# A graph network on one core: x1 + bg2 is stored by the first node pass and loaded by the last stage

## The chip, the cores and the metric

The kernel is written in Bass and runs on one NeuronCore of a Trainium2 chip. The metric is the device time of one execution in microseconds (us). The core has a TensorE (PE, matrix products, with its weight loads PEld), a VectorE (DVE), a ScalarE (ACT), a GpSimd (POOL) and a SyncE (SP), and 16 DMA engines between HBM and the on-chip memories. Each engine works through its own instructions in order and waits on semaphores for the others.

## The reference

Two graph layers over 50,000 nodes of 256 features and 12,500 edges, each followed by a residual and a LayerNorm. The change touches the first and the last lines of this:

```
x1  = layernorm(x + sage2(relu(sage1(x))))            # L0: two SAGE layers, 256 -> 512 -> 256
msg = relu(x1[src] + edge_emb);  aggr = segment_sum(msg, dst)
h   = (x1 + aggr) @ W_g1.T + b_g1
hn  = layernorm(h) * ln_g + ln_b
out = layernorm(x1 + relu(hn) @ W_g2.T + b_g2)
```

Every matrix product in the node passes is made of three products of fp32r halves (high by high, high by low, low by high), so that it has the precision of fp32.

## The kernel before

The program has six parts that run one after the other, with a barrier between two: `setup` (weights are loaded and split), `edge0` and `edge1` (sums over edges for the two SAGE layers), `dense1` (the first node pass: makes x1 for all nodes and stores it in `x1_tab`), `edge2` (messages of the second layer, `agg_tab`), and `dense2` (the last stage, which gives the output).

Both node passes work on groups of 512 nodes (`GROUP`, 98 groups, `NG`), four nodes to a partition (`J` = 4). An engine's work on one group is cut into stages. `pipelined` writes them into that engine's program by hand: step i of an engine holds each of its stages once, and the stage with lag L treats group i - L. The first and last steps are written out, the middle is a loop whose turn has `TURN[0]` steps: four in `dense1` and in the edge parts, eight in `dense2` (`tools(nc, ctx, "f_", 8)`). In a loop the values that semaphore waits are compared with are computed in registers (rows REGISTER_ALU or ISA).

`dense2`, per step: TensorE makes `o_rows(0)` (two of the four row blocks of hidden @ W_g2, in `psO`), `turn_hn` (eight transposes into `psN`), `o_rows(1)`, `u_rows(0)` (rows of (x1 + aggr) @ W_g1, in `psU`), `turn_y` (sixteen transposes that also add x1 and the gathered `ag`, in `psY`) and `u_rows(1)`. Each row block opens with a product that only brings in the bias: `two_rows`, a matrix with two rows of ones, times `bias2[n]`, which holds the high half of the bias in its first row and the low half in the second; b_g1 goes this way into `psU`, b_g2 into `psO`. VectorE's step holds, in this order, `total_o(0)` (psO plus x1 into `os`), the statistics of `us`, first half, `y_lo_` (the low half of yT, from psY), the statistics of `us`, second half, `total_o(1)`, the statistics of `os`, both variances, and `h_lo_`. ScalarE's step: `norm("o")`, `y_hi_`, `keep_u(0)` and `keep_u(1)` (psU into `us`), `norm("u")`, `h_hi_`, the output's store. GpSimd's step: the power -1/2 of the variances, `root("o")` and `root("u")`, and four indirect gathers from `agg_tab`. SyncE loads x1 (a ring of eight buffers, since x1 is kept for the residual) and the slots.

What matters most in the code is the product with the bias and the wait ahead of `u_rows`:

```python
pe.wait_ge(hi, upto(k, u))
pe.wait_ge(lo, upto(k, u))                      # u_rows: y_hi and y_lo
pe.wait_ge(summed[n], upto(k, u, 1, 2, half + 1))
for j in (2 * half, 2 * half + 1):
    pe.matmul(bank[:, j * D:(j + 1) * D], ones2[:], bias2[n][:], start=True, stop=False)
```

`dense1`, per step: TensorE makes `h((0, 1))` (a half of the hidden layer, into `psH`), `z(0)`, `turn_x`, `h((2, 3))`, `z(1)`. VectorE: `relu_lo((0, 1))`, `total(0)`, `x_lo`, `add_x` (the gathered q2 plus x), `relu_lo((2, 3))`, `total(1)`, `variance`. ScalarE makes the high halves, normalizes and stores x1 (`norm`, `store_x1`); GpSimd gathers eight times per group and takes the power.

The profile shortens names: `f_` is dense2, `d_` is dense1, `s_` is setup, x1 shows as `x` and `x_tab`, wg1 and wg2 as `wg`.

Of the kernel before, what the change touches and what calls it, by code (L numbers as in the profile page):

```python
# [161 lines left out]
def build_program(nc, A, out):  # L162
    ctx = ExitStack()
    with ctx:
# [38 lines left out]
        dense2(nc, W, ones2, bias2, cols, ident, minus_half, slot_tab, x1_tab, agg_tab, out)


def setup(nc, A, W, B, ones2, bias2, cols, ident, minus_half, idx_tab, pol_tab, slot_tab, p1_tab, q2_tab,
# [6 lines left out]
    with ctx:  # L213
# [21 lines left out]
        bg = {n: sb(n + "_bg", (P, D)) for n in "uo"}  # L235
# [71 lines left out]
        def _(dve):  # L307
# [34 lines left out]
            for n in "uo":  # L342
# [393 lines left out]
def dense1(nc, A, W, ident, minus_half, slot_tab, p1_tab, q2_tab, x1_tab):  # L736
# [3 lines left out]
    with ctx:  # L740
# [19 lines left out]
        x1_out = S.two("x1_out")  # L760
# [7 lines left out]
        x1_v = x1_tab.rearrange("(g p j) d -> g p (j d)", p=P, j=J)  # L768
# [94 lines left out]
        def _(act):  # L863
# [26 lines left out]
            pipelined(act, NG, [(relu((0, 1)), 1), (norm, 3), (x_hi, 0), (store_x1, 3), (relu((2, 3)), 1)])  # L890
            all_landed(act, x1_out, NG)

        @block.vector
        def _(dve):
# [42 lines left out]
            pipelined(dve, NG, [(relu_lo((0, 1)), 1), (total(0), 2), (x_lo, 0), (add_x, 1), (relu_lo((2, 3)), 1), (total(1), 2),  # L937
# [190 lines left out]
def dense2(nc, W, ones2, bias2, cols, ident, minus_half, slot_tab, x1_tab, agg_tab, out):  # L1128

    ctx = ExitStack()  # L1130
    with ctx:
# [265 lines left out]
```

## Time and profile before

| | |
|---|---|
| median of three runs | 3354.41 us (3348.09 to 3359.18) |
| the profiled execution, its own time | 3352.05 us |
| its span (first to last instruction) | 3350.3 us |
| busy: PE, DVE, ACT, POOL | 3049.2 (91%), 2253.5 (67%), 1674.0 (50%), 2234.1 (67%) us |
| first node pass (dense1) | about 722 to 2086 us |
| last stage (dense2) | about 2340 us to the end |
| HBM read, written | 403.50 MB, 167.49 MB |

Busy time of PE is modelled and overlaps, so a PE that shows as busy may still have room. The profile lists groups of instructions, who waited for whom, the chain of work that ended last, and stretches in order of time. A duration is that of one profiled execution.

### The profile page before, as it was taken

The numbers are of one execution on the slowest core, as the hardware profiler recorded it, in microseconds if no ns is written. First come the engines' busy times: TensorE is split into PE (matmuls) and PEld (weight loads), VectorE is DVE, ScalarE is ACT, GpSimd is POOL, SyncE is SP. The second block draws the span as 40 slices with busy tenths as digits, with TensorE's granted clock in tenths as the row PEclk, the third lists the DMA queues.
The fourth block names the chain that finished last, engine by engine and source line by source line (L and its number), as shares of the span: only waits on it lengthen the run. The fifth ranks groups of instructions, "written<-read, shape, count | busy, mean of one in ns | idle before, by whom it ended". The sixth has DMA issues, their size and how long they took to land. (4 is left out here: it accounts for less than half of the span.)

```text
span 3350.3 us, 71403 instructions
## 1 busy us (share of the span) xinstructions
PE 3049.2 (91%) x22455; PEld 2856.2 (85%) x22455; DVE 2253.5 (67%) x5385; ACT 1674.0 (50%) x2843; POOL 2234.1 (67%) x2266
## 2 busy tenths in 40 slices
PE   2777799979999999999999997887899999999997
PEld 2555799979999999999999997776799999999997
DVE  4878588846666666666666665565477777777776
ACT  0222233323333333333333333444588888888887
POOL 4776688757666666666666663443677777777774
PEclk7999899989999999999999999999899999999999
DMA  4777555557666666766666763555665556555553
GB/s 119 207 206 204 162 183 179 165 164 192 188 189 188 189 188 186 190 188 188 189 188 187 188 188 110 147 165 155 129 169 160 153 159 163 157 165 156 159 159 106
DMA packets 298987, 572.11 MB, mean 171 GB/s; under 512 B 94618, under 2 KB 172832, under 8 KB 298912
## 3 DMA queue, kind: packets, MB, share of 16 engines
q0 software_dynamic: 92512, 257.11, 33.2%
q1 hardware_dynamic: 124864, 147.06, 15.0%
q10 hardware_dynamic: 81536, 167.01, 13.5%
q8 instruction: 39, 0.64, 0.1%
q14 instruction: 36, 0.29, 0.0%
HBM read 403.50 MB, written 167.49 MB: 170 GB/s over the span
## 5 line engine op out<-in xcount | busy, mean ns | idle before, releaser
L875 ACT ACTIVATE d_hT_hi<-d_psH 128x512 fp32r<-128x512 f32 x392 | 234.4, 598 | 723.8 <-PE d_psH L153 723.8
L801 POOL DMA_INDIRECT d_pg<-p_tab,d_slot x392 | 401.1, 1023 | 204.5 <-issue 155.9
L1190 POOL DMA_INDIRECT f_ag<-agg_tab,f_slot x392 | 398.5, 1017 | 168.4 <-issue 154.2
L810 POOL DMA_INDIRECT d_qg<-q_tab,d_slot x392 | 407.9, 1040 | 119.5 <-issue 119.5
L150 PE MATMUL d_psZ<-w2r_hi,d_hT_hi 128*128 128x256 f32 x1568 | 394.0, 283 | 0.0
L151 PE MATMUL d_psZ<-w2r_lo,d_hT_hi 128*128 128x256 f32 x1568 | 393.7, 284 | 0.0
L904 DVE SCALAR_TENSOR_TENSOR d_hT_lo<-d_psH,d_hT_hi 128x512 fp32r<-128x512 f32 x392 | 270.1, 689 | 169.2 <-ACT d_hT_hi L875 169.1
L150 PE MATMUL d_psH<-d_xT_hi,w1r_hi 128*128 128x512 f32 x784 | 343.7, 438 | 0.0
L921 DVE TENSOR_TENSOR d_zs<-d_psZ,d_xb 128x512 f32<-128x512 f32 x196 | 135.6, 692 | 304.8 <-PE d_psZ L153 300.3
L151 PE MATMUL d_psH<-d_xT_lo,w1r_hi 128*128 128x512 f32 x784 | 309.8, 395 | 0.0
L151 PEld LDWEIGHTS d_psZ<-w2r_lo,d_hT_hi 128*128 128x128 f32 x1568 | 296.9, 189 | 8.1
L150 PEld LDWEIGHTS d_psZ<-w2r_hi,d_hT_hi 128*128 128x128 f32 x1568 | 295.9, 189 | 7.4
L1319 DVE TENSOR_TENSOR f_os<-f_psO,f_x 128x512 f32<-128x512 f32 x196 | 133.8, 683 | 193.8 <-PE f_psO L153 182.4
L153 PE MATMUL d_psZ<-w2r_hi,d_hT_lo 128*128 128x256 f32 x1568 | 252.4, 284 | 0.0
L1280 ACT ACTIVATE f_o<-f_os,f_o_shift,f_o_rs 128x256 f32<-128x256 f32 x392 | 203.9, 592 | 89.5 <-POOL f_o_shift L1202 89.5
L153 PE MATMUL d_psH<-d_xT_hi,w1r_lo 128*128 128x512 f32 x784 | 243.8, 392 | 0.0
L159 PE MATMUL d_psH<-ident,d_pg 128*128 128x128 f32 x1568 | 236.1, 273 | 7.0 <-DMA d_pg<-p_tab,d_slot 6.5
L1200 POOL TENSOR_TENSOR f_u_rs<-f_u_ve,minus_half 128x4 f32<-128x4 f32 x98 | 180.8, 1845 | 89.2 <-DVE f_u_ve L1343 89.2
L159 PEld LDWEIGHTS d_psH<-ident,d_pg 128*128 128x128 f32 x1568 | 190.1, 141 | 33.5 <-DMA d_pg<-p_tab,d_slot 6.9
L153 PEld LDWEIGHTS d_psZ<-w2r_hi,d_hT_lo 128*128 128x128 f32 x1568 | 214.8, 189 | 0.0
L882 ACT ACTIVATE d_x<-d_zs,d_shift,d_rs 128x256 f32<-128x256 f32 x392 | 202.8, 590 | 14.9 <-POOL d_shift L819 14.9
L817 POOL TENSOR_TENSOR d_rs<-d_ve,minus_half 128x4 f32<-128x4 f32 x98 | 102.2, 1043 | 156.0 <-DVE d_ve L935 155.9
(194 smaller groups left out, 9515.4 us busy)
## 6 DMA issues: line engine op xcount, KB each, us to landing
d_x<-in_x SPq DMA_DIRECT2D x98, 512.0 KB
x_tab<-d_x ACTq DMA_DIRECT2D x98, 512.0 KB, 4.1
f_x<-x_tab SPq DMA_DIRECT2D x98, 512.0 KB, 6.1
out_rows<-f_o ACTq DMA_DIRECT2D x98, 512.0 KB, 3.5
p_tab<-e_p ACTq DMA_DIRECT2D x49, 512.0 KB
e_line<-in_dst_line SPq DMA_DIRECT2D x144, 128.5 KB, 4.1
xT_tab<-e_xT ACTq DMA_DIRECT2D x49, 256.0 KB, 4.8
e_x<-xT_tab SPq DMA_DIRECT2D x49, 256.0 KB, 3.8
```

The source lines that it names most:

```text
L150: pe.matmul(ps, left(0, k), right(0, k), start=(fresh and k == 0), stop=False, skip_group_check=skip)
L151: pe.matmul(ps, left(0, k), right(1, k), start=False, stop=False, skip_group_check=skip)
L153: final = pe.matmul(ps, left(1, k), right(0, k), start=False, stop=(k == n_k - 1), skip_group_check=skip)
L159: return pe.matmul(ps, tile, ident, start=fresh, stop=closed, is_transpose=True, skip_group_check=True)
L801: pool.indirect_dma_start(out=pg[u][:, j, :], out_offset=None, in_=p1_tab, in_offset=at(slot[u][:, j:j + 1]), bounds_check=bound, oob_is_e ...
L810: pool.indirect_dma_start(out=qg[u][:, j, :], out_offset=None, in_=q2_tab, in_offset=at(slot[u][:, j:j + 1]), bounds_check=bound, oob_is_e ...
L875: act.activation(hT[0][u][:, m, :], psH[m % 2][:], ACT.Relu).then_inc(h_hi, 1)
L882: final = act.activation(x1[u][:, j, :], zs[u][:, j, :], ACT.Identity, bias=shift[u][:, j:j + 1], scale=rs[u][:, j:j + 1])
L904: dve.scalar_tensor_tensor(out=hT[1][u][:, m, :], in0=psH[m % 2][:], scalar=0.0, in1=fl(hT[0][u][:, m, :]), op0=ALU.max, op1=ALU.subtract) ...
L1190: pool.indirect_dma_start(out=ag[u][:, j, :], out_offset=None, in_=agg_tab, in_offset=at(slot[u][:, j:j + 1]), bounds_check=bound, oob_is_ ...
L1200: pool.tensor_tensor(rs[u][:], ve[u][:], minus_half[:], ALU.pow).then_inc(rooted[n], 1)
L1280: final = act.activation(result[u][:, j, :], total[u][:, j, :], ACT.Identity, bias=shift[u][:, j:j + 1], scale=rs[u][:, j:j + 1])
```

## The change

b_g2 no longer goes into `psO` by a product. The row is kept as it is in fp32 (`bg2_row`, the former setup buffer), and its split into halves in `setup` is gone. In `dense1` VectorE adds it to the finished x1 (`add_bg2`, lag 4, behind `add_x`), ScalarE stores the sum in a new table `x1b_tab` (`store_x1b`, lag 5), and ScalarE's `norm` waits until the sum of two groups earlier is made. In `dense2` SyncE loads x1 into a ring of four buffers, freed by `turn_y`, and the sum into another ring of four (`load_again`, lag 6), which `total_o` adds to psO in place of x1, behind a wait for that load (`res_in`). The loops of `dense2` have turns of four steps. The work for b_g1 stays.

```diff
-            for n in "uo":
+            for n in "u":
                 done(dve.tensor_copy(bg_hi[:], bg[n][:]))
...
         x1 = ring(2, "x1", ROWS)
+        x1b = ring(2, "x1b", ROWS)
...
             def norm(k, u):
                 act.wait_ge(rstd, upto(k, u))
+                act.wait_ge(x1b_ok, upto(k, u, 2))
                 act.wait_ge(x1_out[u], landed(k, u, 1))
...
+            def store_x1b(k, u):
+                act.wait_ge(x1b_ok, upto(k, u))
+                act.dma_start(rows(x1b_v, k, u), flat(x1b[u])).then_inc(x1b_out[u], 16)
+
-            pipelined(act, NG, [(relu((0, 1)), 1), (norm, 3), (x_hi, 0), (store_x1, 3), (relu((2, 3)), 1)])
+            pipelined(act, NG, [(relu((0, 1)), 1), (norm, 3), (x_hi, 0), (store_x1, 3), (store_x1b, 5), (relu((2, 3)), 1)])
             all_landed(act, x1_out, NG)
+            all_landed(act, x1b_out, NG)
...
+            def add_bg2(k, u):
+                dve.wait_ge(normed, upto(k, u))
+                dve.wait_ge(x1b_out[u], landed(k, u, 1))
+                dve.tensor_tensor(x1b[u][:], x1[u][:], bg2[:].unsqueeze(1).to_broadcast((P, J, D)),
+                                  ALU.add).then_inc(x1b_ok, 1)
...
-        sb, ring, ps, S = tools(nc, ctx, "f_", 8)
+        sb, ring, ps, S = tools(nc, ctx, "f_")
...
-        x1 = ring(8, "x1", ROWS)
+        x1 = ring(4, "x1", ROWS)
+        x1b = ring(4, "x1b", ROWS)
...
             def load_x1(k, u):
-                sp.wait_ge(summed["o"], upto(k, u, 8, 2))
+                sp.wait_ge(y_ps, upto(k, u, 4))
                 sp.dma_start(flat(x1[u]), rows(x1_v, k, u)).then_inc(x1_in[u], 16)
 
-            pipelined(sp, NG, [(load_x1, 4), (load_slot, 2)])
+            def load_again(k, u):
+                sp.wait_ge(summed["o"], upto(k, u, 4, 2))
+                sp.dma_start(flat(x1b[u]), rows(x1b_v, k, u)).then_inc(res_in[u], 16)
+
+            pipelined(sp, NG, [(load_slot, 0), (load_x1, 0), (load_again, 6)])
...
-                            pe.matmul(bank[:, j * D:(j + 1) * D], ones2[:], bias2[n][:], start=True, stop=False)
+                            if n == "u":
+                                pe.matmul(bank[:, j * D:(j + 1) * D], ones2[:], bias2[n][:], start=True, stop=False)
                             final = product(pe, bank[:, j * D:(j + 1) * D],
                                             lambda s, c: left[s][u][:, c, j * P:(j + 1) * P],
-                                            lambda s, c: W[weight][s][:, c, :], KD, fresh=False)
+                                            lambda s, c: W[weight][s][:, c, :], KD, fresh=(n == "o"))
...
                     dve.wait_ge(normed["o"], upto(k, u, 2))
+                    dve.wait_ge(res_in[u], landed(k, u, ring=4))
                     dve.wait_ge(row_ps["o"], upto(k, u, 0, 2, half + 1))
                     dve.tensor_tensor(os_[u][:, j:j + 2, :], psO[:].rearrange("p (j d) -> p j d", j=J)[:, j:j + 2, :],
-                                      x1[u][:, j:j + 2, :], ALU.add).then_inc(summed["o"], 1)
+                                      x1b[u][:, j:j + 2, :], ALU.add).then_inc(summed["o"], 1)
```

TensorE, in the loop of `dense2`, at the start of `o_rows(0)`. Before, each of the two row blocks opens with the product of `o_bias`:

```order
L1236 REGISTER_ALU
L1238 MATMUL f_psO<-o_bias,two_rows 128x256
L150 MATMUL f_psO<-wg2_hi,f_hT_hi1 128x256
L151 MATMUL f_psO<-wg2_lo,f_hT_hi1 128x256
L150 MATMUL f_psO<-wg2_hi,f_hT_hi1 128x256
L151 MATMUL f_psO<-wg2_lo,f_hT_hi1 128x256
L153 MATMUL f_psO<-wg2_hi,f_hT_lo1 128x256 x2
L1238 MATMUL f_psO<-o_bias,two_rows 128x256
```

The same place now:

```order
L1257 REGISTER_ALU
L150 MATMUL f_psO<-wg2_hi,f_hT_hi1 128x256
L151 MATMUL f_psO<-wg2_lo,f_hT_hi1 128x256
L150 MATMUL f_psO<-wg2_hi,f_hT_hi1 128x256
L151 MATMUL f_psO<-wg2_lo,f_hT_hi1 128x256
L153 MATMUL f_psO<-wg2_hi,f_hT_lo1 128x256 x2
```

Nothing else moved: `o_rows` has 12 products in place of 14 in each half, and a step has four products less.

VectorE, in the loop of `dense2`, a late step of the turn, at `total_o(0)`; the names in brackets are the semaphores that a row waits for (a freed semaphore keeps an old name: `e0_xT_ok` is `row_ps["o"]`, `e0_slot_put1` and its like are `res_in`). Before, the addition itself carries two waits in four of the eight steps of a turn; in the other four a register row takes the first of them:

```order
L1312 TENSOR_TENSOR f_hT_lo<-f_hf,f_hT_hi 128x1024 [waits e0_xT_ok,e0_rank_ok]
L1319 TENSOR_TENSOR f_os<-f_psO,f_x 128x512 [waits e0_xT_ok,f_normedo]
L1328 REGISTER_ALU
L1330 BN_STATS f_u_st<-f_us 128x6 [waits e0_s_ok]
L1330 BN_STATS f_u_st<-f_us 128x6
L1305 REGISTER_ALU
L1306 TENSOR_TENSOR f_yT_lo<-f_psY,f_yT_hi 128x1024 [waits e0_ones_ok]
```

Now, in every step of the turn, a register row takes the waits for `normed` and for the load:

```order
L1334 TENSOR_TENSOR f_hT_lo<-f_hf,f_hT_hi 128x1024 [waits e0_xT_ok,e0_rank_ok]
L1341 REGISTER_ALU [waits e0_slot_put1,f_normedo]
L1342 TENSOR_TENSOR f_os<-f_psO,f_x1b 128x512 [waits e0_xT_ok]
L1351 REGISTER_ALU
L1353 BN_STATS f_u_st<-f_us 128x6 [waits e0_s_ok]
L1353 BN_STATS f_u_st<-f_us 128x6
L1327 REGISTER_ALU
L1328 TENSOR_TENSOR f_yT_lo<-f_psY,f_yT_hi 128x1024 [waits e0_ones_ok]
```

The work between `total_o(0)` and `y_lo_` kept its order.

VectorE, in the loop of `dense1`, around `add_x` (`d_xb`). Before:

```order
L897 TENSOR_TENSOR d_xT_lo<-d_psT,d_xT_hi 128x1024 [waits e0_p1_out0]
L913 TENSOR_TENSOR d_xb<-d_qg,d_x 128x1024 [waits e0_x_ps,s_small_in,e0_slot_put1]
L903 REGISTER_ALU
L904 SCALAR_TENSOR_TENSOR d_hT_lo<-d_psH,d_hT_hi 128x512 [waits e0_waited]
L903 REGISTER_ALU
```

Now:

```order
L907 TENSOR_TENSOR d_xT_lo<-d_psT,d_xT_hi 128x1024 [waits e0_waited]
L923 TENSOR_TENSOR d_xb<-d_qg,d_x 128x1024 [waits e0_s_hi,s_small_in,e0_slot_put1]
L927 ISA [waits e1_q2_ok]
L928 TENSOR_TENSOR d_x1b<-d_x,bg_row 128x1024 [waits e0_xT_out2]
L913 REGISTER_ALU
L914 SCALAR_TENSOR_TENSOR d_hT_lo<-d_psH,d_hT_hi 128x512 [waits e0_rank_ps]
```

The new addition stands ahead of `relu_lo((2, 3))`, with its waits for the normalized x1 and for the store of two groups earlier.

## Rows read from the trace of the kernel before

**Rows 1.** Stretches: us, PE, PEld, DVE, ACT, POOL busy, clock, DMA share, GB/s.

```profile
1000.00:1500.00 500.00, 500.00 (x3447) 459.74 (x3447) 306.56 (x641) 193.19 (x323) 340.41 (x359) 1.00 0.69 187
2500.00:3000.00 500.00, 484.50 (x4053) 474.58 (x4050) 379.96 (x1211) 440.27 (x761) 374.78 (x405) 1.00 0.58 159
```

**Rows 2.** Waits in 2500 to 3300 us: who, for whom, us, times, longest.

```profile
PE f_psU L1238 <- DVE f_yT_lo L1306: 25.0, 79, 2.4
...
ACT f_o L1280 <- POOL f_o_shift L1202: 75.0, 77, 3.8
...
DVE f_os L1319 <- PE f_psO L153: 156.3, 78, 3.7
```

**Rows 3.** Timeline of dense2, two steps: start, us, engine, line, operation.

```profile
2800.84 0.90 PEld L159 LDWEIGHTS f_psN<-ident,f_hn 128*128 128x128 f32 x8
2801.22 0.69 DVE L1319 TENSOR_TENSOR f_os<-f_psO,f_x 128x512 f32<-128x512 f32 x1 [1.94 <-PE f_psO L153]
...
2810.66 0.90 PEld L159 LDWEIGHTS f_psN<-ident,f_hn 128*128 128x128 f32 x8
2810.97 0.69 DVE L1319 TENSOR_TENSOR f_os<-f_psO,f_x 128x512 f32<-128x512 f32 x1 [1.99 <-PE f_psO L153]
2811.57 0.74 DVE L1330 BATCH_NORM_STATS2 f_u_st<-f_us 128x6 f32<-128x256 f32 x2
2812.23 1.21 DVE L1306 TENSOR_TENSOR f_yT_lo<-f_psY,f_yT_hi 128x1024 fp32r<-128x1024 f32 x1
2813.67 0.19 PEld L1238 LDWEIGHTS f_psU<-u_bias,two_rows 128*128 128x128 f32 x1 [0.41 <-issue]
```

**Rows 4.** The chain that ended last, in order of time: start, us, what.

```profile
2811.80 0.12 PE f_psO L1238
2811.92 0.12 PE f_psO L150
```

**Rows 5.** Timeline of dense2, ScalarE, the same step.

```profile
2807.62 2.08 ACT L1280 ACTIVATE f_o<-f_os,f_o_shift,f_o_rs 128x256 f32<-128x256 f32 x4 [1.10 <-POOL f_o_shift L1202]
...
2810.51 1.06 ACT L1290 ACTIVATE f_us<-f_psU 128x512 f32<-128x512 f32 x2
```

**Rows 6.** Groups of POOL instructions in 2500 to 3300 us: busy, mean ns, idle before.

```profile
L1200 POOL TENSOR_TENSOR f_u_rs<-f_u_ve,minus_half 128x4 f32<-128x4 f32 x81 | 151.6, 1871 | 54.2 <-DVE f_u_ve L1343 54.2
L1200 POOL TENSOR_TENSOR f_o_rs<-f_o_ve,minus_half 128x4 f32<-128x4 f32 x81 | 87.3, 1077 | 1.8
```

**Rows 7.** Timeline of dense2, GpSimd and VectorE, at a late power.

```profile
2608.05 1.22 DVE L1312 TENSOR_TENSOR f_hT_lo<-f_hf,f_hT_hi 128x1024 fp32r<-128x1024 f32 x1
2608.11 2.07 POOL L1200 TENSOR_TENSOR f_o_rs<-f_o_ve,minus_half 128x4 f32<-128x4 f32 x1
```

**Rows 8.** The chain that ended last, `turn_y` of three successive steps.

```profile
2606.13 1.75 PE f_psY L159 x16
...
2618.66 2.79 PE f_psY L159 x16
...
2629.53 1.75 PE f_psY L159 x16
```

**Rows 9.** Timeline of dense1, a step: VectorE, then TensorE.

```profile
1508.74 1.21 DVE L913 TENSOR_TENSOR d_xb<-d_qg,d_x 128x1024 f32<-128x1024 f32 x1
1509.87 0.69 DVE L904 SCALAR_TENSOR_TENSOR d_hT_lo<-d_psH,d_hT_hi 128x512 fp32r<-128x512 f32 x1
...
1512.87 0.60 PE L159 MATMUL d_psH<-ident,d_pg 128*128 128x128 f32 x4
```

**Rows 10.** Timeline, the end of dense1 and the first load behind it.

```profile
2079.26 2.08 ACT L882 ACTIVATE d_x<-d_zs,d_shift,d_rs 128x256 f32<-128x256 f32 x4 [3.67 <-POOL d_shift L819]
...
2086.72 0.35 SPq L993 DMA_DIRECT2D e_raw<-in_edge_t  x1
```

**Rows 11.** Timeline of setup, VectorE: the first split of bg2 and what follows.

```profile
33.73 0.29 DVE L343 CAST s_bg_hi<-s_o_bg 128x256 fp32r<-128x256 f32 x1
...
35.42 0.69 DVE L350 CAST wc_hi<-s_ps_wc 128x512 fp32r<-128x512 f32 x1
```

**Rows 12.** DMA in 800 to 2000 us: queue, packets, MB, share; x1 stores, KB, us.

```profile
q10 hardware_dynamic: 12384, 45.09, 9.7%
...
x_tab<-d_x ACTq DMA_DIRECT2D x86, 512.0 KB, 4.1
```

More of the change, by code:

```diff
@@ L171, in build_program @@
         x1_tab = dram("x1_tab", (NPAD, D))
+        x1b_tab = dram("x1b_tab", (NPAD, D))
         xT_tab = dram("xT_tab", (D, EPAD))
@@ L190, in build_program @@
         ones2 = sb("two_rows", (P, P), F32R)
-        bias2 = {n: sb(n + "_bias", (P, D), F32R) for n in "uo"}
+        bias2 = {n: sb(n + "_bias", (P, D), F32R) for n in "u"}
+        bg2 = sb("bg2_row", (P, D))
         with ExitStack() as edges:
@@ L196, in build_program @@
             inv_deg = edges.enter_context(nc.sbuf_tensor("inv_deg", (P, NT), F32))
-            setup(nc, A, W, B, ones2, bias2, cols, ident, minus_half, idx_tab, pol_tab, slot_tab, p1_tab, q2_tab,
+            setup(nc, A, W, B, ones2, bias2, bg2, cols, ident, minus_half, idx_tab, pol_tab, slot_tab, p1_tab, q2_tab,
                   agg_tab)
@@ L200, in build_program, with setup @@
             edge1(nc, A, W, B, ident, idx_tab, inv_deg, slot_tab, xT_tab, p1_tab, q2_tab)
-        dense1(nc, A, W, ident, minus_half, slot_tab, p1_tab, q2_tab, x1_tab)
+        dense1(nc, A, W, bg2, ident, minus_half, slot_tab, p1_tab, q2_tab, x1_tab, x1b_tab)
         edge2(nc, A, W, cols, ident, idx_tab, pol_tab, x1_tab, agg_tab)
-        dense2(nc, W, ones2, bias2, cols, ident, minus_half, slot_tab, x1_tab, agg_tab, out)
-def setup(nc, A, W, B, ones2, bias2, cols, ident, minus_half, idx_tab, pol_tab, slot_tab, p1_tab, q2_tab,
+        dense2(nc, W, ones2, bias2, cols, ident, minus_half, slot_tab, x1_tab, x1b_tab, agg_tab, out)
+def setup(nc, A, W, B, ones2, bias2, bg2, cols, ident, minus_half, idx_tab, pol_tab, slot_tab, p1_tab, q2_tab,
           agg_tab):
@@ L234, in setup @@
         pol_t = sb("pol_t", (P, P))
-        bg = {n: sb(n + "_bg", (P, D)) for n in "uo"}
+        bg = {"u": sb("bg1", (P, D)), "o": bg2}
         bg_hi = sb("bg_hi", (P, D), F32R)
@@ L759, in dense1 @@
         x_in, slot_in, pg_in, qg_in = (S.ring(n, 4) for n in ("x_in", "slot_in", "pg_in", "qg_in"))
-        x1_out = S.two("x1_out")
+        x1_out, x1b_out = S.two("x1_out"), S.two("x1b_out")
+        x1b_ok = sem("x1b_ok")
         waited, xT_ps, xT_hi, xT_lo, h_ps, h_hi, h_lo = (sem(n) for n in (
@@ L767, in dense1 @@
         x_v = A["x"].rearrange("(g p j) d -> g p (j d)", p=P, j=J)
-        x1_v = x1_tab.rearrange("(g p j) d -> g p (j d)", p=P, j=J)
+        x1_v, x1b_v = (t.rearrange("(g p j) d -> g p (j d)", p=P, j=J) for t in (x1_tab, x1b_tab))
         slot_v = slot_tab.rearrange("(g p j) o -> g p (j o)", p=P, j=J)
@@ L935, in variance @@
                 dve.tensor_scalar(ve[u][:], mv[u][:, :, 1], EPS, None, ALU.add).then_inc(var_ok, 1)
-            pipelined(dve, NG, [(relu_lo((0, 1)), 1), (total(0), 2), (x_lo, 0), (add_x, 1), (relu_lo((2, 3)), 1), (total(1), 2),
+            pipelined(dve, NG, [(relu_lo((0, 1)), 1), (total(0), 2), (x_lo, 0), (add_x, 1), (add_bg2, 4), (relu_lo((2, 3)), 1), (total(1), 2),
                                 (variance, 2)])
@@ L1125, in _, with dense2 @@
             pipelined(dve, NB, [(scan, 4), (keeps, 2), (scaled, 0), (r_lo_, 2), (rp_lo_, 1)])
-def dense2(nc, W, ones2, bias2, cols, ident, minus_half, slot_tab, x1_tab, agg_tab, out):
+def dense2(nc, W, ones2, bias2, cols, ident, minus_half, slot_tab, x1_tab, x1b_tab, agg_tab, out):
     ctx = ExitStack()
     with ctx:
-        sb, ring, ps, S = tools(nc, ctx, "f_", 8)
+        sb, ring, ps, S = tools(nc, ctx, "f_")
         sem = S.sem
@@ L1156, in dense2 @@
         block = ctx.enter_context(nc.Block())
-        x1_v = x1_tab.rearrange("(g p j) d -> g p (j d)", p=P, j=J)
+        x1_v, x1b_v = (t.rearrange("(g p j) d -> g p (j d)", p=P, j=J) for t in (x1_tab, x1b_tab))
         o_v = out.rearrange("(g p j) d -> g p (j d)", p=P, j=J)
```

8 lines of the change are left out of this document (4 added, 4 removed).

## The prediction

> **What bounds the kernel now.** I read the stretches first, then who waits for whom, then the chain that ended last and the timeline of one step. In the first node pass TensorE is busy for all of 500 us [rows 1], and nothing there makes it wait. In the last stage it is busy for 484.5 of 500 us, at a granted clock of 1.00 (2.4 GHz), but ScalarE is busy for 440 of 500 and the waits go in a circle [rows 1, 2]: VectorE waits for `psO` in 78 of some 80 steps (156.3 us, 2.0 us a step), and TensorE waits for `y_lo_` in 79 (25.0 us, 0.32 us a step). So neither engine alone sets the length of a step. The step is a loop of two parts. TensorE ends `o_rows(0)` and goes on with `turn_hn` and `o_rows(1)`; meanwhile VectorE does `total_o(0)`, two statistics and `y_lo_`, and only when that is done may TensorE start `u_rows(0)`. The timeline has it [rows 3]: `turn_hn` starts at 2810.66, VectorE's addition at 2810.97, `y_lo_` ends at 2812.23 + 1.21 = 2813.44, and the weights for `u_rows(0)` are loaded at 2813.67. That is 3.01 us set by VectorE. The rest of the step, `u_rows(0)`, `turn_y`, `u_rows(1)` and `o_rows(0)`, is set by TensorE.
>
> Two steps differ a little. In one VectorE starts 0.38 us behind the start of `turn_hn`, in the next 0.31 us [rows 3]; the first is an addition that carries two waits, the second one whose first wait a register row took over (the order shows both forms, four steps of eight each). The step from 2800.84 to 2810.66 has 9.82 us; one of the other kind is 0.07 us shorter.
>
> **The change, part by part.**
>
> *The products in the last stage.* One product of 256 columns takes 0.12 us of TensorE's time: the chain shows one start at 2811.80 and the next at 2811.92 [rows 4]. Four go from each step, 0.48 us, but only two of them count. The two in `o_rows(1)` lie beside VectorE's 3.01 us; without them TensorE waits 0.24 us longer for `y_lo_`. The two in `o_rows(0)` lie in TensorE's part, and each step gets shorter by 0.24 us. Steps 6 to 97, that is 92, hold both `o_rows` and `turn_y`: 92 x 0.24 = 22.1 us less. The last steps, without `turn_y`, run through powers and normalizations, and I count nothing there. The Trainium skill (TensorE: Matmul & The Clock Gate, "Wait — 56ns, not 53.3ns?") gives the warm distance of two products as N / 2.4 GHz and some 2.5 ns, an estimate of 109 ns for 256 columns, and by it the term would be 184 x 0.109 = 20.1 us. The row shows 0.12 us.
>
> *The waits on the addition.* In the loop of four each `total_o` has its other waits on a register row, as the order shows. Half of the 80 looped steps lose the 0.07 us: 40 x 0.07 = 2.8 us less. The written-out steps carry three waits on the addition where it was two; that is a dozen steps at some 0.07 us, within the rounding. The new step has 9.75 - 0.24 = 9.51 us, against a mean of 9.79 now.
>
> *Turns of four.* Twice as many branches. In the present loop no step is longer at the branch than these 9.82 and 9.75 us, so I price it at nothing.
>
> *Who is late next.* The other circle goes over two steps: VectorE's variances, GpSimd's powers and gathers, ScalarE's `norm("o")`, `y_hi_` and `keep_u(0)`, then VectorE's statistics of `us`. In the step shown the first half of `us` is written at 2810.51 + 1.06 / 2 = 2811.04 and the statistics start at 2811.57 [rows 3, 5]: 0.53 us of room. As this circle covers two steps, shortening a step by 0.27 us takes 0.5 us of the room. It just suffices, so I put 1 us for the steps in which it doesn't. GpSimd itself waits 54.2 / 81 = 0.67 us a step for the variance [rows 6] and keeps 0.4.
>
> *Stalls.* Now and then GpSimd is late, and two steps that should take 19.6 us take 2629.53 - 2606.13 = 23.4 [rows 8]. There are three such places in the last stage, this the worst. With half a microsecond less room each costs some 0.7 us more: 2 us.
>
> *The loads.* SyncE issues one more load of 512 KB a step. The sum for group g is asked for when group g - 4 has been added, four steps (38 us) ahead of its use. The DMA share of 0.58 [rows 1] rises by the price of one transfer: the queue of stores moved 45.09 MB in 9.7% of 1200 us [rows 12], 116 us for 86 stores, 1.35 us each, so 1.35 / 9.5 = 0.14. At about 0.73 I hide it, and count 1.35 us once, where the first four loads of x1 now go out together with the first gathers. `load_slot` and `load_x1` stand behind `load_again` in SyncE's order, both several steps ahead of use.
>
> *The first pass.* VectorE gets one addition of 128x1024, both inputs in SBUF, the shape of `add_x`: 1.21 us [rows 9]. 98 of them are 119 us of work, on an engine that is busy for 307 of 500 us [rows 1]. Queued behind it are `relu_lo((2, 3))` and, for that, TensorE's next `h((0, 1))`. The first low half now starts at 1509.87, right behind `add_x`, and takes 0.69 us; it would end at 1511.77, and TensorE uses it from 1512.87 on [rows 9]. The room is 1.1 us, so the addition is hidden. Its waits are met: x1 of group i - 4 was normalized in ScalarE's step before, and the store that it waits for was issued a step before ((2086 - 722) / 98 = 13.9 us for a step) and lands in 4.1 us [rows 12]. The stores add 1.35 us a step, 1.35 / 13.9 = 0.10 to a DMA share of 0.69 [rows 1, 12]. Bounds for the body: nothing, and 20 us if gathers then come late now and then; I take nothing, as no row shows TensorE waiting for a gather once the pass is under way. The end is longer: the last x1 is finished at 2081.34 and the next part's first load is at 2086.72 [rows 10]; now the addition (1.21) and its store come behind it. With the stores queueing up to one transfer (1.35) that is 1.2 to 2.6 us; I take 2.
>
> *Setup.* Four dependent VectorE instructions go, from 33.73 to 35.42 [rows 11], on the chain that ends the part: 1.7 us less.
>
> *The sum.* Gains 22.1 + 2.8 + 1.7 = 26.6. Losses 1 + 2 + 1.35 + 2 = 6.4. Net 20.2 us less. The profiled execution has 3352.05 us, so 3331.8; the median of the three runs, 3354.41, is 2.4 above it, so I predict 3334 us. With the terms at their ends this case runs from 3326 to 3343.
>
> **The rivals.**
>
> *The circle over GpSimd and ScalarE sets the step.* For it: ScalarE waits for GpSimd 75.0 / 77 = 0.97 us a step [rows 2], and the room of 0.53 us above is all but used up. Against: the step shown is the tightest of four. If turns of four cost it 0.25 us over two steps, the step is 9.65 us and the loop gains 80 x 0.14 = 11.2, not 22 and 2.8; then 3354.4 - 11.2 - 1.7 + 5.4 = 3347.
>
> *Everything counts.* If VectorE's part were not the limit, all four products would: 92 x 0.48 = 44.2 with 2.8 and 1.7, against 6.4: 3312. The 79 waits for `y_lo_` [rows 2] speak against it.
>
> *Slower: a power falls beside `h_lo_`.* The power for `o` takes 1.08 us, the one for `u`, which starts together with VectorE's `h_lo_` (two inputs in SBUF), takes 1.87 [rows 6]; and where the first came late and fell beside `h_lo_` too, it took 2.07 [rows 7]. ScalarE's `norm("o")` waits for it. If this came to stand in every step, the second circle would be 1.0 us longer; less the typical room of 0.6, over two steps, each step would have 9.79 + 0.2 us, and 92 x 0.2 = 18 us more than now: with 1.7 gained in setup and 3.4 lost at the two stage ends, 3374. It decides when GpSimd's step grows by more than the 0.4 us that it keeps. The Trainium skill (SBUF — State Buffer, "Who interferes with whom") has a VectorE instruction with two SBUF inputs contend with a GpSimd instruction that reads SBUF; the two prices of the power agree.
>
> *The first pass gives it back.* If the stores made gathers late (the 20 us above), the result is no change, 3354. If `add_bg2` waited for its store, VectorE, and soon TensorE, would lose it in each of 98 steps, far over 3400; that needs a landing of over 14 us where it is 4.1.
>
> **How the numbers follow.** The sum as it stands has 0.64, the circle over GpSimd 0.15, everything counts 0.04, the power 0.08, given back 0.06, the waiting store 0.03. A measurement of this kernel tells about 0.3% (10 us) from no change. Faster by more than that: nearly all of the first (0.63), the third, and a little of the second (0.03), 0.70. Within it: the rest of the second, the given back, 0.18. Slower 0.12. The range 3325 to 3353 holds the first two cases and the edge of the fourth; 0.2 is left out.
>
> **What would show it.** In the last stage a looped step of 9.51 us in place of 9.82 and 9.75, the same 3.0 us from `turn_hn` to `u_rows(0)`, and TensorE waiting some 0.55 us a step for `y_lo_`. VectorE's additions always 0.31 us behind `turn_hn`. If a wait of VectorE for ScalarE's `us` appears in most steps, the first rival holds. A power for `o` of 2 us in most steps is the slower one. In the first pass TensorE still without a wait, the new addition at 1.2 us and the step unchanged; any wait of TensorE for the gathers, or a step longer by more than 0.02 us, proves me wrong there. VectorE's waits for the new load should not appear.

## The result and the profile after

The changed kernel takes 3338.3 us (median of six runs, 3335.3 to 3345.6), the kernel before in the same comparison 3355.9 us. The ratio is 0.9951 with a 95% interval of 0.9938 to 0.9965, so it is faster by 16 us. The profiled execution has a span of 3336.5 us, 13.8 us less than the 3350.3 of before. The forecast was 20 less.

The stretches, the same two as in [rows 1], with the same columns:

```profile
1000.00:1500.00 500.00, 500.00 (x3447) 459.64 (x3446) 344.32 (x676) 193.43 (x323) 357.87 (x359) 1.00 0.81 225
2500.00:3000.00 500.00, 471.48 (x3925) 461.16 (x3924) 389.06 (x1245) 443.04 (x775) 382.95 (x414) 0.99 0.80 216
```

TensorE is busy for 471.5 of 500 us in the last stage, where it was 484.5: work went, and the idle time grew. The waits in 2500 to 3300 us say where it is idle, answering to [rows 2]:

```profile
DVE f_os L1342 <- PE f_psO L153: 142.7, 79, 4.6
ACT f_o L1302 <- POOL f_o_shift L1223: 81.3, 76, 3.5
PE f_psU L1260 <- DVE f_yT_lo L1328: 43.6, 80, 2.9
DVE f_os L1342 <- ACT f_o L1302: 10.8, 3, 3.6
```

TensorE waits 43.6 / 80 = 0.55 us a step for `y_lo_`, against 0.32 before. The timeline of one step (start, us) answers to [rows 3]:

```profile
2798.53 0.90 PEld L159 LDWEIGHTS f_psN<-ident,f_hn 128*128 128x128 f32 x8
2798.83 0.69 DVE L1342 TENSOR_TENSOR f_os<-f_psO,f_x1b 128x512 f32<-128x512 f32 x1 [1.76 <-PE f_psO L153]
2799.44 0.74 DVE L1353 BATCH_NORM_STATS2 f_u_st<-f_us 128x6 f32<-128x256 f32 x2
2800.10 1.21 DVE L1328 TENSOR_TENSOR f_yT_lo<-f_psY,f_yT_hi 128x1024 fp32r<-128x1024 f32 x1
2801.54 0.19 PEld L1260 LDWEIGHTS f_psU<-u_bias,two_rows 128*128 128x128 f32 x1 [0.65 <-issue]
...
2808.07 0.90 PEld L159 LDWEIGHTS f_psN<-ident,f_hn 128*128 128x128 f32 x8
```

From `turn_hn` to `u_rows(0)` it is 2801.54 - 2798.53 = 3.01 us, as before, and the step is 2808.07 - 2798.53 = 9.54 us. VectorE's addition starts 0.30 us behind `turn_hn`.

Where the 13.8 us come from is read at the borders of the parts, by the first and last products of each (us, before and after):

| | before | after | difference |
|---|---|---|---|
| first product of edge0 (setup ahead of it) | 45.5 | 43.4 | -2.1 |
| edge0 to the first product of dense1 | 652.6 | 655.2 | +2.6 |
| dense1, first to last product | 1377.4 | 1377.1 | -0.3 |
| last product of dense1 to the first of edge2 | 15.5 | 19.3 | +3.8 |
| edge2 and the way to `psY` | 261.5 | 263.3 | +1.7 |
| dense2, first `psY` to last `psO` | 985.9 | 966.4 | -19.5 |
| behind it | 11.9 | 11.8 | 0.0 |

The end of the first pass shows in one row of TensorE, whose bracket is the wait since the last product of dense1, before (15.48, to 2091.00) and now:

```profile
2094.99 0.55 PE L150 MATMUL e_ps_r<-e_rp_hi,we_hi 65*128 65x256 f32 x1 [19.28 <-DVE e_rp_lo L1117]
```

What fills it, on ScalarE, VectorE and SyncE, to be read against [rows 10]:

```profile
2076.18 0.44 ACTq L897 DMA_DIRECT2D x1b_tab<-d_x1b  x1
...
2079.45 2.08 ACT L887 ACTIVATE d_x<-d_zs,d_shift,d_rs 128x256 f32<-128x256 f32 x4 [3.67 <-POOL d_shift L823]
2079.85 1.23 DVE L928 TENSOR_TENSOR d_x1b<-d_x,bg_row 128x1024 f32<-128x1024 f32 x1 [1.80 <-DMA x1b_tab<-d_x1b]
2081.55 0.34 ACTq L893 DMA_DIRECT2D x_tab<-d_x  x1
2081.93 5.26 ACTq L897 DMA_DIRECT2D x1b_tab<-d_x1b  x3
2085.60 1.22 DVE L928 TENSOR_TENSOR d_x1b<-d_x,bg_row 128x1024 f32<-128x1024 f32 x1 [4.53 <-DMA x1b_tab<-d_x1b]
2090.61 0.35 SPq L1009 DMA_DIRECT2D e_raw<-in_edge_t  x1
```

The last x1 is finished at 2081.53, but its sum is made only at 2085.60: `x1b` has two buffers, and VectorE waits for the store of two groups earlier, which stands behind that last `norm` in ScalarE's order. So the rows show the ring of two at the end, and not the addition alone; a ring of four wasn't run.

### The profile page after: what moved, and what is told of

It reads as the page before. It is cut to its first block and busy times, and to the rows that moved or that the text cites. A ratio compares the mean times of both kernels' runs of the same rounds, so it can differ in the third digit from the quotient of the medians.

```text
span 3336.5 us, 72118 instructions
## 1 busy us (share of the span) xinstructions
PE 3008.2 (90%) x22063; PEld 2816.5 (84%) x22063; DVE 2355.9 (71%) x5479; ACT 1665.3 (50%) x2843; POOL 2275.4 (68%) x2266
## 5 line engine op out<-in xcount | busy, mean ns | idle before, releaser
L814 POOL DMA_INDIRECT d_qg<-q_tab,d_slot x392 | 453.2, 1156 | 119.5 <-issue 119.5
L914 DVE SCALAR_TENSOR_TENSOR d_hT_lo<-d_psH,d_hT_hi 128x512 fp32r<-128x512 f32 x392 | 261.0, 685 | 146.0 <-ACT d_hT_hi L879 146.0
L1342 DVE TENSOR_TENSOR f_os<-f_psO,f_x1b 128x512 f32<-128x512 f32 x196 | 133.7, 682 | 177.9 <-PE f_psO L153 164.8
L150 PE MATMUL f_psO<-wg_hi,f_hT_hi 128*128 128x256 f32 x784 | 214.0, 295 | 2.6 <-DVE f_os L1342 2.6
```

The source lines that it names most:

```text
L150: pe.matmul(ps, left(0, k), right(0, k), start=(fresh and k == 0), stop=False, skip_group_check=skip)
L814: pool.indirect_dma_start(out=qg[u][:, j, :], out_offset=None, in_=q2_tab, in_offset=at(slot[u][:, j:j + 1]), bounds_check=bound, oob_is_e ...
L914: dve.scalar_tensor_tensor(out=hT[1][u][:, m, :], in0=psH[m % 2][:], scalar=0.0, in1=fl(hT[0][u][:, m, :]), op0=ALU.max, op1=ALU.subtract) ...
```

## The experiments

Each was timed against the kernel before on the same chip. Kernels of different chips are compared by their ratios. Two numbers per run are used throughout, worked out from the 82 steps of dense2 that follow the first ten, each from one `turn_y` to the next, in the one profiled execution: the **typical step** (mean of those within 0.25 us of their median) and the **excess** of all 82 over it, which is what the stalls cost. Before has 9.78 and 7.0 us, the changed kernel 9.53 and 11.7. The excess differs from execution to execution: the two runs on the first pass below have the same `dense2` as the changed kernel, except for the table that it loads, and have 10.5 and 11.9.

**Which of the four products count?** Two runs of the kernel before, each with one condition, `half == 0` in the first and `half == 1` in the second. Both leave b_g2 out of half of the rows:

```diff
-                            pe.matmul(bank[:, j * D:(j + 1) * D], ones2[:], bias2[n][:], start=True, stop=False)
+                            bare = n == "o" and half == 0
+                            if not bare:
+                                pe.matmul(bank[:, j * D:(j + 1) * D], ones2[:], bias2[n][:], start=True, stop=False)
...
-                                            lambda s, c: W[weight][s][:, c, :], KD, fresh=False)
+                                            lambda s, c: W[weight][s][:, c, :], KD, fresh=bare)
```

> The kernel before without the two products of b_g2 that open the row blocks of o_rows(0); the two of o_rows(1) stay (b_g2 is left out of half of each group's rows). My theory (these two lie in TensorE's part of the step, with nothing beside them): 92 x 0.24 = 22 us less than before, 3334, and a looped step of 9.58 and 9.51 in place of 9.82 and 9.75 us. Rival, the circle over GpSimd and ScalarE binds as soon as the step shrinks: step 9.65, 11 us less, 3345.

> The kernel before without the two products of b_g2 in o_rows(1) alone; those of o_rows(0) stay (b_g2 is left out of the other half of the rows). My theory (VectorE's 3.01 us from turn_hn to u_rows lies beside them): no change, 3354 to 3356, the step still 9.82 and 9.75 us, and TensorE's wait for y_lo_ grows from 0.32 to 0.56 us a step. Rival, every product counts: 22 us less, 3334, and the wait stays at 0.32.

Without the products of `o_rows(0)`: 3334.6 us, ratio 0.9951 (0.9937 to 0.9965). Without those of `o_rows(1)`: 3351.5 us, ratio 0.9995 (0.9986 to 1.0004), no change. TensorE's waits for `y_lo_` in 2500 to 3300 us, in the first run and in the second:

```profile
PE f_psU L1240 <- DVE f_yT_lo L1308: 28.2, 79, 2.7
```

```profile
PE f_psU L1240 <- DVE f_yT_lo L1308: 44.4, 80, 2.7
```

0.36 us a step, and 0.56. The products of `o_rows(1)` turn into waiting one for one, as the working said; those of `o_rows(0)` shorten the looped steps to 9.60 and 9.53 us. The typical step is 9.56 us, 0.22 less than before, which is 92 x 0.22 = 20 us; some 6 of them are lost again, as the excess is 13.2 us where before has 7.0. So half of the removed products give as much as the whole change. The second run has an excess of 9.9 us with a typical step of 9.78, the same as before, so excess can also differ where the step doesn't.

With both pairs gone, condition `n == "o"` (b_g2 is left out of all rows):

> The kernel before without any of the four products of b_g2 (b_g2 is left out); loads, turns of eight and the first pass are those of before. My theory (only the two of o_rows(0) count): like the run without those two alone, 17 to 19 us less than before, 3334, with TensorE waiting 0.55 us a step for y_lo_. Rival, the pair of o_rows(1) counts once the other is gone: 3315 to 3325.

3335.4 us, ratio 0.9950 (0.9937 to 0.9964), a typical step of 9.56 us, an excess of 16.1, and 47.3 us of waiting in 79 steps, 0.60 each. The second pair is worth nothing with the first gone either. Since this kernel has no second table and no second load, the change's loads cost nothing in dense2 that can be seen.

**The first pass.** The changed kernel without addition and store; then with the addition but without its store. In both, the last stage loads its second copy from `x1_tab`, so b_g2 is left out. The edit of the first run:

```diff
-                act.wait_ge(x1b_ok, upto(k, u, 2))
...
-            pipelined(act, NG, [(relu((0, 1)), 1), (norm, 3), (x_hi, 0), (store_x1, 3), (store_x1b, 5), (relu((2, 3)), 1)])
+            pipelined(act, NG, [(relu((0, 1)), 1), (norm, 3), (x_hi, 0), (store_x1, 3), (relu((2, 3)), 1)])
...
-            all_landed(act, x1b_out, NG)
...
-            pipelined(dve, NG, [(relu_lo((0, 1)), 1), (total(0), 2), (x_lo, 0), (add_x, 1), (add_bg2, 4), (relu_lo((2, 3)), 1), (total(1), 2),
+            pipelined(dve, NG, [(relu_lo((0, 1)), 1), (total(0), 2), (x_lo, 0), (add_x, 1), (relu_lo((2, 3)), 1), (total(1), 2),
...
-                sp.dma_start(flat(x1b[u]), rows(x1b_v, k, u)).then_inc(res_in[u], 16)
+                sp.dma_start(flat(x1b[u]), rows(x1_v, k, u)).then_inc(res_in[u], 16)
```

The second run keeps `add_bg2` and `norm`'s wait for it; what goes is the store, and with it `add_bg2`'s wait for `x1b_out`.

> The changed kernel without the addition and its store in the first pass; the last stage loads its second copy from x1_tab (b_g2 is left out). The traces of before and after differ by 3.8 us from the last product of the first pass to the first of edge2, and by 1.7 us in edge2 itself, whose code is the same. My theory: the 3.8 are the addition and its store behind the last group, and go; the 1.7 are what edge2 varies by, and stay or not: 3334.5 against 3338.3 of the changed kernel. Rival, the second table costs something in the body of the pass too, or edge2's 1.7 come from it: 3332 or less. Rival, the end differs by chance: 3338.

> The changed kernel with the addition of b_g2 kept in the first pass but its sum never stored; the last stage loads its second copy from x1_tab (b_g2 is left out). From the last product of the first pass to the first of edge2: 15.6 us without addition and store, 19.3 with both. My theory: the addition is 1.2 of these 3.7 and the store 2.5, so 16.8. And the gathers of q2 (d_qg) take 1156 ns with both and 1044 with neither: theory, the addition on VectorE lengthens them, and 1150 stays; rival, the store does, and it is 1045.

Without both: 3327.8 us, ratio 0.9932 (0.9918 to 0.9946). With the addition alone: 3330.6 us, 0.9942 (0.9923 to 0.9961). The wait at the end of the pass, in that order:

```profile
2087.97 0.55 PE L150 MATMUL e_ps_r<-e_rp_hi,we_hi 65*128 65x256 f32 x1 [15.59 <-DVE e_rp_lo L1115]
```

```profile
2098.30 0.55 PE L150 MATMUL e_ps_r<-e_rp_hi,we_hi 65*128 65x256 f32 x1 [16.45 <-DVE e_rp_lo L1115]
```

15.6 with neither, 16.5 with the addition, 19.3 with both: the addition is 0.9 of the 3.7 us, the store 2.8. The body of the pass is 1377.1 to 1379.5 us in all kernels. The first run was expected at 3334.5 us and came out 7 lower, where the rival had 3332 or less. Of the difference to the changed kernel, 6 us by the ratios, whose intervals overlap, 3.7 us are shown at the end of the pass, and the rest isn't.

**The form of the loop.** One word in the changed kernel:

```diff
-        sb, ring, ps, S = tools(nc, ctx, "f_")
+        sb, ring, ps, S = tools(nc, ctx, "f_", 8)
```

> The changed kernel with turns of eight in the last stage, as before; now the addition of total_o carries three waits itself in four of eight steps. My theory (a wait that the addition carries itself costs 0.07 us a step): looped steps of 9.53 and 9.60 us or a little over, 3 to 6 us more than the changed kernel, 3341 to 3344. Rival, the form of the waits costs nothing, and the steps are all 9.53: 3338. Rival, turns of four cost branches: 3336 or less.

3339.2 us, ratio 0.9960 (0.9946 to 0.9974). 3341 to 3344 was expected. Against 0.9951 for turns of four this is unclear, as the intervals overlap. The steps are there: 9.53 in one half and 9.59 to 9.63 in the other, where turns of four have 9.53 and 9.54 in all. But the excess is 9.4 us in place of 11.7, and dense2 as a whole comes out the same (922.7 us and 923.2 from the first `psO`). In the whole time the shorter wait of the steps can't be told from the scatter of the excess.

**The other side: give VectorE's path its time back.** If `total_o(0)`, statistics, `y_lo_` set the 3.0 us, then `y_lo_` must go ahead of the statistics. The swap, in the changed kernel and in the kernel before:

```diff
-            pipelined(dve, NG, [(total_o(0), 6), (stats("u", us, 0), 2), (y_lo_, 1), (stats("u", us, 1), 2),
+            pipelined(dve, NG, [(total_o(0), 6), (y_lo_, 1), (stats("u", us, 0), 2), (stats("u", us, 1), 2),
```

> The changed kernel with y_lo_ ahead of the statistics of us, first half, on VectorE (two stages swapped, nothing else). My theory (VectorE's path total_o, statistics, y_lo_ sets the 3.0 us from turn_hn to u_rows, and TensorE waits 0.55 us a step in it): the wait goes, TensorE's own work is then 9.53 - 0.55 = 8.98 us, GpSimd keeps 0.5 us a step, so the step comes to 9.0 to 9.2 us, and the kernel to 3338 - 92 x 0.33 to 0.5 = 3292 to 3308. Rival, the circle over GpSimd and ScalarE already binds: step 9.4 or more, 3325 or more. The three stalls should cost more than before.

> The kernel before with the same swap, y_lo_ ahead of the statistics of us, all products of b_g2 kept. My theory: TensorE's wait of 0.32 us a step goes, 9.79 becomes 9.45 to 9.5 us, about 3325, and with the swap all four products would count, so that the changed kernel with the swap is up to 92 x 0.48 = 44 us faster than this one if nothing else binds. Rival: the wait isn't VectorE's order, no change, 3352.

In the kernel before: 3325.6 us, ratio 0.9923 (0.9910 to 0.9937), and faster than the change. The time is the expected one, the steps are not: 9.45 to 9.5 us was expected, and 52 of the 82 steps take 9.29 us, which is TensorE's own length, while 29 take more than 10. The mean is 9.68 us against 9.87 before, 15 us for the 82, and a further 9 us come from the first ten steps and the last five. The waits in 2500 to 3300 us have the same circle as the next kernel, in fewer steps:

```profile
DVE f_os L1319 <- ACT f_o L1280: 69.7, 30, 3.5
```

In the changed kernel: 3335.4 us, ratio 0.9949 (0.9935 to 0.9963), where 3292 to 3308 was expected: my theory missed, and the rival, the circle over GpSimd and ScalarE, holds. The steps alternate between 8.9 and 10.3 us. The waits in 2500 to 3300 us name it:

```profile
DVE f_os L1342 <- ACT f_o L1302: 98.3, 40, 3.6
ACT f_o L1302 <- POOL f_o_shift L1223: 90.5, 41, 3.6
```

Every second `total_o(0)` waits 2.5 us for `norm("o")` of two groups earlier, since `os` has two buffers. And `y_hi_` stands behind that same `norm("o")` on ScalarE: `norm("o")` starts at 2684.91 in one such step, `y_hi_` at 2686.90, `y_lo_` at 2687.93, and TensorE waits 1.25 us for it.

**Room for that circle.** Two edits: `y_hi_` ahead of `norm("o")`, and four buffers for `os` and its statistics.

```diff
-            pipelined(act, NG, [(norm("o", os_, o), 7), (y_hi_, 0), (keep_u(0), 1), (keep_u(1), 1),
+            pipelined(act, NG, [(y_hi_, 0), (norm("o", os_, o), 7), (keep_u(0), 1), (keep_u(1), 1),
...
-        os_ = ring(2, "os", ROWS)
+        os_ = ring(4, "os", ROWS)
...
-                    dve.wait_ge(normed["o"], upto(k, u, 2))
+                    dve.wait_ge(normed["o"], upto(k, u, 4))
```

with the rings of `LN["o"]` and GpSimd's wait in `root("o")` four deep in the same way.

> The changed kernel with y_lo_ early on VectorE (as in the run before), and with room for the other circle: y_hi_ ahead of norm(o) on ScalarE, and four buffers of os and its statistics in place of two. In the run with y_lo_ alone, steps of 8.9 and 10.3 us took turns, VectorE waited 2.5 us for ScalarE's norm(o) in every second one, and y_hi_ stood behind that norm. My theory: these two orders were the other circle; with them gone TensorE's 8.9 us or GpSimd's own work (4 gathers 5.7 us, powers and products 3.5: 9.2, or 8.4 where the power for u isn't lengthened) sets the step: 8.9 to 9.2 us, 3338 - 92 x 0.33 to 0.63 = 3280 to 3308. Rival: GpSimd's own work binds at 9.5 or more, 3335.

> The same three edits on the kernel before, products of b_g2 kept. TensorE's own step is 9.29 us here. My theory: 9.3 us in every step, 3352 - 92 x 0.5 = 3306, and the changed kernel with room is 0.1 to 0.4 us a step faster than this, since now all four products count up to GpSimd's bound. Rival: GpSimd binds both alike and the two are within 5 us, with this one ahead by what the second table costs in the first pass.

> The changed kernel with the room alone (y_hi_ ahead of norm(o), four buffers of os and its statistics), VectorE's order as it was. The looped step should stay 9.53 us, since VectorE's 3.0 us still set it. My theory of the stalls (each begins with a gather that GpSimd issues 1.7 us late, and costs more than that because norm(o) is late for total_o and y_hi_): with room the three places cost 1.7 us each or less in place of 11.7 together, so 7 to 10 us less than the changed kernel, 3329 to 3331. Rival: the cost of a stall doesn't depend on that room, 3338.

> The changed kernel with y_lo_ early on VectorE and y_hi_ ahead of norm(o) on ScalarE, but os and its statistics in two buffers as they were. It tells which part of the room counts: with both parts 3285 us, with neither 3335. My theory: total_o still waits for norm(o) of two groups earlier, which waits for GpSimd's power, so most of the gain is missing: 3310 to 3335, with VectorE's wait for ScalarE's f_o back. Rival: it was y_hi_ alone, behind norm(o), that held TensorE: 3285 to 3290.

| | us | ratio (95%) | typical step, excess |
|---|---|---|---|
| changed, early `y_lo_`, room | 3284.9 | 0.9792 (0.9775 to 0.9809) | 9.07, 4.6 |
| before, early `y_lo_`, room (3306 expected) | 3296.1 | 0.9828 (0.9813 to 0.9843) | 9.29, 0.3 |
| changed, room alone | 3328.1 | 0.9925 (0.9908 to 0.9942) | 9.53, 4.6 |
| changed, early `y_lo_`, `y_hi_` early, two buffers | 3323.9 | 0.9918 (0.9899 to 0.9937) | 8.9 and 10.2 in turns |

With both orders and the buffers the changed kernel takes 3284.9 us, 2.1% less than before, and it is the best of all (expected 3280 to 3308). It is 11 us faster than its twin on the kernel before, and its typical step 0.22 us shorter, which is less than the 0.48 us of four products. That all four count until another bound is met shows in the first full steps of both runs, of 8.81 to 8.84 us and of 9.28 to 9.29. The twin is at TensorE's own length, as its stretch 2500 to 3000 us shows:

```profile
2500.00:3000.00 500.00, 500.00 (x4306) 499.73 (x4306) 405.93 (x1294) 463.69 (x808) 399.40 (x431) 1.00 0.61 170
```

The best kernel is at GpSimd's, which waits for another engine in four places of 2500 to 3260 us. Its timeline there has GpSimd from one power for `o` to the next without a wait for another engine, 2714.37 - 2705.43 = 8.94 us, of which the four gathers with what lies between take the most:

```profile
2705.43 1.05 POOL L1221 TENSOR_TENSOR f_o_rs<-f_o_ve,minus_half 128x4 f32<-128x4 f32 x1
2706.56 0.93 POOL L1223 TENSOR_TENSOR f_o_shift<-f_o_shift,f_o_rs 128x4 f32<-128x4 f32 x1
2707.44 1.00 POOL L1221 TENSOR_TENSOR f_u_rs<-f_u_ve,minus_half 128x4 f32<-128x4 f32 x1
2708.53 0.20 POOL L1223 TENSOR_TENSOR f_u_shift<-f_u_shift,f_u_rs 128x4 f32<-128x4 f32 x1
2709.35 1.08 POOL L1211 DMA_INDIRECT f_ag<-agg_tab,f_slot  x1 [0.63 <-issue]
...
2714.37 1.05 POOL L1221 TENSOR_TENSOR f_o_rs<-f_o_ve,minus_half 128x4 f32<-128x4 f32 x1
```

The last run tells which half of the room counts more: without the four buffers the alternation is back, and the time is 3323.9. Against the early `y_lo_` alone (0.9949), `y_hi_` ahead of `norm("o")` gives some 10 us and the buffers the other 40; the buffers without `y_hi_` ahead weren't run. VectorE's wait in 2500 to 3280 us of this last run:

```profile
DVE f_os L1342 <- ACT f_o L1302: 102.9, 44, 3.6
```

**What a stall is.** The room alone, with VectorE's order as it was, leaves the step at 9.53 us and takes 7.1 of the 11.7 us of excess: about 9 us less than the changed kernel. That shows what makes a stall long. In each of the fourteen traces GpSimd is late three times in dense2 for the same reason, 26 steps apart: between the first gather of a group and the second lie 2.00 us in place of 0.30. In the changed kernel:

```profile
2602.97 1.08 POOL L1211 DMA_INDIRECT f_ag<-agg_tab,f_slot  x1 [0.72 <-issue]
2606.05 1.00 POOL L1211 DMA_INDIRECT f_ag<-agg_tab,f_slot  x1 [2.00 <-issue]
...
2609.66 1.88 POOL L1221 TENSOR_TENSOR f_o_rs<-f_o_ve,minus_half 128x4 f32<-128x4 f32 x1
```

Those 1.70 us push the power for `o` beside VectorE's `h_lo_`, where it takes 1.88 us and not 1.05; `norm("o")` is late, and with it `total_o(0)` and `y_hi_`. VectorE, there:

```profile
2609.42 1.22 DVE L1334 TENSOR_TENSOR f_hT_lo<-f_hf,f_hT_hi 128x1024 fp32r<-128x1024 f32 x1
2614.25 0.69 DVE L1342 TENSOR_TENSOR f_os<-f_psO,f_x1b 128x512 f32<-128x512 f32 x1 [3.62 <-ACT f_o L1302]
```

The `turn_y` rows of the chain, now, and then with the room:

```profile
2607.51 1.75 PE f_psY L159 x16
2620.91 3.17 PE f_psY L159 x16
2631.86 1.75 PE f_psY L159 x16
```

```profile
2606.50 1.75 PE f_psY L159 x16
2617.55 1.75 PE f_psY L159 x16
```

The two steps of the first have 24.35 us where two typical ones have 19.07, 5.3 more, against 3.8 more in [rows 8]. With the room the one late step has 11.05 us, 1.5 more, and the next is 9.53 again. So the same 1.7 us of GpSimd cost 1.5 us with room and up to 5.3 without it. That the shorter step had used up this room is an argument: the longer step of before, with the same two buffers, has 3.8, 1.0 and 2.2 us more at its three places, and the run without the products of `o_rows(1)`, whose step is as long, has 9.9 us of excess. Why GpSimd is late every 26 steps stays open. It isn't a fixed number of gathers: in the first pass, with eight gathers a step, the gap is 1.63 us in place of 0.30 every 11 steps, 88 gathers, where in the last stage it is 104.

## Why the prediction was right, and where it was not

The direction, the size (16 us by the ratio, 17.6 between the medians, forecast 20) and the mechanism held. By its own steps:

- *Two of the four products count.* Shown by the two runs with one pair each: 0.9951 and 0.9995.
- *The step of 9.51 us.* It is 9.53, from a typical step of 9.78: 0.25 us less, forecast 0.27. `turn_hn` to `u_rows(0)` 3.01 us, and the wait for `y_lo_` 0.55 us, both as said.
- *The double wait, 0.07 us in half of the steps.* The turns of eight have it, 0.06 to 0.10 us in half of the steps. But in the whole time it can't be found: the excess of the turns of eight is 2.3 us smaller, and the intervals overlap. The 2.8 us of this term are shown in the steps, not in the time.
- *Stalls, 2 us.* **Mis-sized**: the excess grew from 7.0 to 11.7 us, 4.7. The term took the half microsecond of lost room as 0.7 us at each place; but a late power also falls beside `h_lo_` and costs 0.8 more, and the delay goes through `norm("o")` to both `total_o(0)` and `y_hi_`. The runs without products and without any second load have 13.2 and 16.1 us of excess, so the transfers aren't needed for it. How much is the shorter step isn't settled: one execution each was profiled, and the run without the products of `o_rows(1)` has 9.9 us at the old step. The slower rival's mechanism (the power beside `h_lo_`) is real, but only at these places.
- *Who is late next, 1 us, and the loads, 1.35 us.* Neither loss shows. VectorE waits for ScalarE's `us` in three places of 2500 to 3300 us, 1.5 us together, before in three with 2.0. From the last product of edge2 to the first of `psY` it is 16.6 us, before 16.4, and 16.0 to 16.7 in all kernels. These two losses that didn't come nearly make up for the stalls' 2.7 us too few: that dense2 as a whole, 19.5 us less, comes close to the forecast is partly luck.
- *The end of the first pass, 2 us.* **Mis-sized** too: 3.8. The term had the addition and one transfer, and left out that `x1b` has two buffers, so that the last sum waits 4.5 us for a store that ScalarE issues behind its last `norm`.
- *The body of the first pass, nothing.* Held: 1377.1 us against 1377.4, the addition 1.2 us, TensorE without a wait for it.
- *Setup, 1.7 us less.* The first product of edge0 came 2.1 us earlier, but the next part's first load is at 340.80 against 341.60, only 0.8 earlier. Among all kernels edge0, from its first product to its last transposes of ranks, takes 278 to 285 us, so what of the 1.7 us remained can't be read.
- *DMA share 0.79 and 0.73.* 0.81 and 0.80. Adding the price of one transfer fell short in the last stage. The queue rows of 2500 to 3000 us, before and then after, say why:

```profile
q0 software_dynamic: 9689, 26.46, 26.6%
q1 hardware_dynamic: 14686, 26.84, 16.9%
```

```profile
q0 software_dynamic: 9955, 27.22, 35.6%
q1 hardware_dynamic: 22087, 53.61, 30.8%
```

  The gathers (q0) moved nearly the same bytes in 35.6% where it was 26.6%: transfers that share the engines lengthen each other. It stayed hidden, as the waits for `res_in` never show. The share also differs where nothing was changed: in edge1, at 400 to 600 us, it reads 0.59 before and 0.71 after, at 182 and 180 GB/s. But for the last stage the traces agree: q0 has 32.6 to 40.0% in the eight kernels with the second load, and 26.4 to 28.1% in the six without it.

What isn't settled: the forecast was 20 less and the profiled execution has 13.8 less; 1.8 us of the gap are at the end of the first pass and 4.3 in the edge parts. edge1 and edge2, whose code the change leaves alone, take 332.4 and 247.1 us on average in the eight kernels with the changed tables, 330.0 and 244.2 in the six with the old ones. Single kernels of one kind differ by up to 6 us, so these 5 us may be chance or a price of the second table's place in memory; no run here separates the two. It would be about the gap between 20 and 16. Of the sum itself the gains in the steps are shown best; the losses missed in both directions.

## What to carry to other kernels

Before work is taken off an engine, ask at each instruction whether it lies in the piece of the step that this engine sets; here half of the removed work lay beside another engine's path and turned into waiting, and two swapped stages gave more than the whole edit. A shorter step also leaves less room in every other circle, and an occasional delay costs more where there is no room (5.3 us here, and 1.5 with it): look for what limits the second circle (a ring of two buffers, an operation behind a waiting one) and widen it together with the edit. Price a new buffered store at the end of a stage by its ring, not by its transfer alone.

## What the runs showed of the hardware

- **A gather's instruction on GpSimd that begins beside a VectorE addition is held until that addition ends.** In the first pass the first gather of q2 can now meet two additions in a row. GpSimd and VectorE, at one such place:

```profile
1509.39 1.62 POOL L814 DMA_INDIRECT d_qg<-q_tab,d_slot  x1 [0.31 <-issue]
...
1511.32 1.00 POOL L814 DMA_INDIRECT d_qg<-q_tab,d_slot  x1 [0.30 <-issue]
```

```profile
1508.93 1.22 DVE L923 TENSOR_TENSOR d_xb<-d_qg,d_x 128x1024 f32<-128x1024 f32 x1
1510.06 1.22 DVE L928 TENSOR_TENSOR d_x1b<-d_x,bg_row 128x1024 f32<-128x1024 f32 x1
```

  It takes 1.62 us, others 2.0; the next takes 1.00. It ends at 1511.01, 0.86 us behind the end of the first addition (1510.15), the one that was under way when it began, and before the end of the second (1511.28). All 71 gathers of q2 over 1.15 us in this trace end 0.87 to 0.88 us behind the addition under way at their start, and the 38 in whose time an addition only begins take 1.00 us. So an addition that begins later doesn't hold a gather. The kernel before has 23 such long gathers of 392, with its one addition; there are 25 without addition and store, and 74 with the addition alone. The mean of all is 1040 ns before, 1156 after, 1044 without addition and store, and 1163 with the addition alone: it is the addition and not the store. The Trainium skill (SBUF — State Buffer, "Who interferes with whom") says that a VectorE instruction with two SBUF inputs contends with a GpSimd instruction that reads SBUF, and the trace agrees, as this gather takes its row numbers from SBUF. The Trainium skill (SBUF — State Buffer, "Who interferes with whom") also infers that such an instruction doesn't hold up the making of a DMA's descriptors. The trace doesn't contradict it: only the beginning of a gather is held, and its last 0.87 us run beside the second addition at full speed. That the held part is the reading of the row numbers is an argument from this.
- **The price goes to whichever GpSimd instruction meets `h_lo_`.** In dense2 it was the power for `u` (1.83 us on average in the changed kernel, 1.03 in the best one), and in the best kernel it is the small product for `o`, 0.20 us alone and 0.92 to 1.20 beside `h_lo_`.
- **GpSimd's late gather.** 2.00 in place of 0.30 us between two gathers, every 26 steps of dense2, in all fourteen traces, with turns of four and of eight.
